# Graph attention on one core: two rounds of scores back to back, softmax factors applied to the values, first bank of scores copied by ScalarE

**Trace summary.** The page is one execution under the profiler, slowest core; times in us unless marked ns, Lnnn a source line. Parts: engine busy times, 40 slices in busy tenths (PEclk is TensorE's granted clock), DMA queues, the critical chain, the costliest instruction groups (busy, mean ns, idle before and its releaser), DMA issues. The chain is left out here.

```text
span 1708.5 us, 45986 instructions
## 1 busy us (share of the span) xinstructions
PE 1697.7 (99%) x14385; PEld 1385.0 (81%) x14385; DVE 1632.1 (96%) x5814; ACT 1368.4 (80%) x5137; POOL 961.3 (56%) x1513
## 2 busy tenths in 40 slices
PE   9999999999999999999999999999999999999998
PEld 8888888888888888888888888888888888888876
DVE  8999999999999999999999999999999999999998
ACT  8878787788778877888788878887888788877876
POOL 3255556556565565555655655556556555565554
PEclk9999999999999999999999999999999999999999
DMA  7777777778777777778777777787777787777776
GB/s 243 205 214 213 231 236 223 227 217 236 222 220 229 232 218 224 226 214 242 216 228 225 227 230 219 217 240 224 228 219 230 223 230 225 231 219 228 216 219 191
DMA packets 275764, 382.61 MB, mean 224 GB/s; under 512 B 25152, under 2 KB 156480, under 8 KB 275392
## 3 DMA queue, kind: packets, MB, share of 16 engines
q1 hardware_dynamic: 275376, 379.42, 75.8%
q10 hardware_dynamic: 144, 0.26, 0.1%
HBM read 212.86 MB, written 166.72 MB: 222 GB/s over the span
## 5 line engine op out<-in xcount | busy, mean ns | idle before, releaser
L920 ACT ACTIVATE e_sb<-neg_a,neg_max 128x128 f32<-128x128 f32 x2048 | 793.1, 391 | 178.5 <-DVE neg_max L1110 178.5
L1110 DVE CUSTOM_DVE_ANT_0 neg_a<-ps_s,adj_sb 128x128 f32<-128x128 f32 x2048 | 440.7, 287 | 8.1 <-PE ps_s L713 6.3
L578 PE MATMUL ps_w<-xt_hi,w_lo 128*128 128x512 f32 x1012 | 409.3, 404 | 0.0
L579 PE MATMUL ps_w<-xt_lo,w_hi 128*128 128x512 f32 x1012 | 396.3, 392 | 0.0
L920 ACT ACTIVATION_READ_ACCUMULATOR e_sb<-neg_a,neg_max 128x1 f32 x2048 | 388.9, 190 | 0.0
L1166 DVE STREAM_TRANSPOSE e_b<-e_sb 128x1024 f32<-128x1024 f32 x254 | 316.3, 1245 | 27.3 <-DVE e_sb L1156 0.9
L1156 DVE SCALAR_TENSOR_TENSOR e_sb<-e_sb,r_inv 128x1024 f32<-128x1024 f32 x256 | 317.5, 1240 | 7.9 <-DVE r_inv L1150 0.2
L1118 DVE TENSOR_REDUCE neg_min<-neg_a 128x16 f32<-128x2048 f32 x128 | 292.6, 2286 | 4.4
L440 POOL TENSOR_TENSOR o_lo<-o_sb,o_hi 128x512 fp32r<-128x512 f32 x126 | 163.2, 1295 | 214.4 <-ACT o_sb L837 206.1
L581 PE MATMUL ps_w<-xt_hi,w_hi 128*128 128x512 f32 x1012 | 271.2, 390 | 0.0
L578 PEld LDWEIGHTS ps_w<-xt_hi,w_lo 128*128 128x128 f32 x1012 | 189.7, 187 | 57.2 <-issue 12.5
(11 more groups left out here) (137 smaller groups left out, 2779.6 us busy)
## 6 DMA issues: line engine op xcount, KB each, us to landing
blocks<-e_b SPq DMA_DIRECT2D x1016, 128.0 KB, 2.2
e_t<-blocks SPq DMA_DIRECT2D x126, 1024.0 KB, 7.3
x_sb<-x SPq DMA_DIRECT2D x121, 256.0 KB, 4.9
out<-x_sb SPq DMA_DIRECT2D x121, 256.0 KB, 3.4
xt_raw<-xt SPq DMA_DIRECT2D x120, 256.0 KB, 5.0
adj_sb<-adj SPq DMA_DIRECT2D x32, 256.0 KB, 5.2
neg_a<-xt SPq DMA_DIRECT2D x4, 256.0 KB, 4.9
v_sb<-wv SPq DMA_DIRECT2D x4, 256.0 KB, 6.8
```

The source lines that it names most:

```text
L578: pe.matmul(out, lhs_lo(c), rhs_hi(c), start=(c == 0), stop=False)
L579: pe.matmul(out, lhs_hi(c), rhs_lo(c), start=False, stop=False)
L920: last = act.activation(e_sb[:, i, h, :], neg_a[:, i, h, :], ACT.Exp, scale=-1.0, bias=neg_max[:, i, h:h + 1], accum_out=sums[:, i, h:h + 1])
L1110: last = dve.tensor_tensor_reduce(out=neg_a[:, i, h, :], in0=ps_s[h][:, i * NODES:(i + 1) * NODES], in1=adj_sb[:, g % PAIR, i, :], scale=- ...
```

**Starting point.**

| what | value |
|---|---|
| measured time, median of 3 (lowest to highest) | 1710.56 us (1709.97 to 1710.89) |
| span of the profiled execution | 1708.5 us |
| TensorE matmul busy | 1697.7 us (99%), 14385 instructions |
| VectorE busy | 1632.1 us (96%) |
| ScalarE busy | 1368.4 us (80%) |
| GpSimd busy | 961.3 us (56%) |
| mean granted TensorE clock | 0.998 |
| main DMA queue, share of 16 engines | 75.8% |
| ScalarE copy of 128x512 from PSUM, mean | 598 ns |
| VectorE statistics of 128x512, mean | 694 ns |

**Computes.**

```python
q, k, v = (split_heads(x @ W.T) for W in (Wq, Wk, Wv))
a = jnp.einsum('bhnd,bhmd->bhnm', q, k) * D ** (-0.5) + (adj + adj)[:, None]
row_nonzero = jnp.any(a != 0, axis=-1, keepdims=True)
a = jnp.where(row_nonzero, a, -jnp.inf)
p = jax.nn.softmax(a, axis=-1)
p = jnp.where(jnp.isnan(p), 0.0, p)
o = jnp.einsum('bhnm,bhmd->bhnd', p, v)
out = layernorm(x + merge_heads(o) @ Wo.T)
```

**Change tried.** Rounds 0 to 123 are taken in pairs; the last four keep the old form. TensorE makes the scores of both rounds of a pair one after the other, into the two halves of PSUM, then the values of two earlier rounds, and then the pair's eight products, in the half of the pair's first scores as VectorE empties it. The first bank of those scores is copied to SBUF by ScalarE (`head_out`), and VectorE takes it last, from the copy. The exponentials are no longer divided by their sums: the factors are transposed, stored, loaded again spread over the partitions (`save_factors`, `move_factors`), and VectorE multiplies the values by them when it empties their bank into SBUF (`scale_values`), from where ScalarE makes the high part. The second copy of the values by ScalarE falls away. Bias and exponentials now share one buffer, of which there are two.

```diff
+def products(s):
+
+    if s < 0:
+        return BEFORE
+    g = s // 2
+    if s == 0:
+        return [("k", 0, 2), ("q", 0, 2), ("k", 0, 3), ("q", 0, 3)] + [("v", 0, i) for i in range(GG)]
+    if s % 2:
+        a, b, to, of = 0, 1, g + 1, g - 1
     else:
-        plan = PLAN[t]
-    return [(kind, g + ahead, index) for kind, index, ahead in plan]
+        a, b, to, of = 2, 3, g, g - 2
+    todo = [("k", to, a), ("q", to, a), ("k", to, b), ("q", to, b), ("v", to, a), ("o", of, a), ("o", of, b), ("v", to, b)]
+    return [p for p in todo if p[1] >= 0]
...
+def bank_plan():
+
+
+    place, before = {}, {}
+    for n, use in enumerate(BEFORE):
+        place[use], before[use] = (1, n), None
+    for s in range(SUPERS):
+        uses = [("values", p, 0) for p in valued(s)] + products(s)
+        if s == SUPERS - 1:
+            for f in range(SINGLE, PHASES):
+                uses += [("values", p, 0) for p in late_valued(f)] + late_products(f)
+            uses += [("o", GROUPS - 1, i) for i in (0, 2, 3)] + [("values", LAST - 1, 0)]
+        for n, use in enumerate(uses):
+            place[use] = (s % 2, n % BANKS)
+            before[use] = uses[n - BANKS] if n >= BANKS else ("scores", 2 * s, n)
...
+def score_set(f):
+
+    return 0 if f >= SINGLE else (f // 2 + f) % 2
...
+            def save_factors(f):
+
+                sp.wait_ge(factors_turned, f + 1)
+                if f > 1:
+                    sp.wait_ge(factors_moved[f % PAIR], 16 * TH * (f // PAIR))
+                to = factors_d[f % PAIR].rearrange("r (b j) -> r b j", b=BLOCKS)
+                for b in range(BLOCKS):
+                    sp.dma_start(to[:, b], r_t[BLOCK * b:BLOCK * b + GG * TH, f % PAIR, :]
+                                 ).then_inc(factors_saved[f % PAIR], 16)
+
+            def move_factors(f):
+
+                sp.wait_ge(factors_saved[f % PAIR], 16 * BLOCKS * (f // PAIR + 1))
+                if f > 1:
+                    sp.wait_ge(scaled, f - 1)
+                for h in range(TH):
+                    row = factors_d[f % PAIR, GG * h:GG * (h + 1)].rearrange("r n -> (r n)")
+                    sp.dma_start(r_sb[HD * h:HD * (h + 1), f % PAIR, :],
+                                 row.unsqueeze(0).to_broadcast([HD, GG * NODES])).then_inc(factors_moved[f % PAIR], 16)
...
+            def wait_emptied(use):
+
+                kind, g, index = use
+                if kind == "scores" and index == 0:
+                    pe.wait_ge(head_copied, g // 2 + 1)
+                elif kind == "scores":
+                    pe.wait_ge(biased, GG * g + index)
+                elif kind == "values" and g < SINGLE:
+                    pe.wait_ge(scaled, g + 1)
...
             def scores(f):
+
+                pe.wait_ge(q_copied, f + 1)
+                if f % 2 and f < SINGLE:
+                    if f > 1:
+                        wait_emptied(products(f // 2 - 1)[-1])
+                elif f:
                     pe.wait_ge(biased, GG * f)
-                else:
-                    pe.wait_ge(first_q_copied, 1)
                 slot = f % TILES % 2
+                to = ps[score_set(f)]
...
+            product("k", 0, 1)
+            product("q", 0, 1)
+            for s in range(SUPERS):
+                scores(2 * s)
+                scores(2 * s + 1)
+                for p in valued(s):
+                    values(p, range(GG), values_bank(p))
+                for kind, g, index in products(s):
+                    product(kind, g, index)
...
+            def head_out(f):
+
+                if f:
+                    act.wait_ge(biased, GG * (f - 1))
+                act.wait_ge(scores_done, f + 1)
+                copy(s_sb[:, :], ps[score_set(f)][0][:, :]).then_inc(head_copied, 1)
...
+                act.wait_ge(min_done, 2 * f + i // 2 + 1)
+                e = e_sb[f % PAIR]
+                for h in range(TH):
+                    last = act.activation(e[:, i, h, :], e[:, i, h, :], ACT.Exp, scale=-1.0,
+                                          bias=neg_max[:, f % PAIR, i, h:h + 1], accum_out=sums[:, f % PAIR, i, h:h + 1])
...
+                    act.wait_ge(scaled, f + 1)
+                    copy(o_hi[:, slot, :], o_sb[:, f % PAIR, :]).then_inc(o_hi_done, 1)
+                    return
...
+                    take_nth(s - 1, len(products(s - 1)) - 1)
+                head_out(2 * s)
+                if s:
+                    exps(2 * s - 1, 2)
+                    exps(2 * s - 1, 3)
+                chunk_hi(chunk(s, 0))
+                if s == 0:
+                    staged_hi(1, 0)
+                    staged_hi(1, 1)
+                exps(2 * s, 0)
+                take_nth(s, 0)
+                for p in valued(s):
+                    values_hi(p)
+                if s == 0:
+                    staged_hi(1, 2)
+                    staged_hi(1, 3)
+                exps(2 * s, 1)
+                take_nth(s, 1)
+                exps(2 * s, 2)
+                take_nth(s, 2)
+                exps(2 * s, 3)
+                take_nth(s, 3)
+                chunk_hi(chunk(s, 1))
+                exps(2 * s + 1, 0)
+                if s == 1:
                     weight_hi("o")
-                else:
-                    normalise(f - O_LAG - 2)
-                chunk_hi(late_chunk(f))
-                for s in range(2, len(slots(f))):
-                    if slots(f)[s][0] != "o" or s < len(slots(f)) - 1:
-                        take(f, s)
-
+                ready = outputs(s - 1)
+                for n in range(4, len(products(s)) - 1):
+                    take_nth(s, n)
+                    if n == 4:
+                        if ready:
+                            normalise(ready[0])
+                        exps(2 * s + 1, 1)
+                    if n == 5 and ready:
...
+                for h in (0, 1, 2, 3) if f % 2 else (1, 2, 3, 0):
+                    copied = f % 2 == 0 and h == 0
+                    if copied:
+                        dve.wait_ge(head_copied, f // 2 + 1)
+                    for i in range(GG):
+                        last = bias_block(f, i, h, e_sb[f % PAIR], s_sb if copied else None)
+                    last.then_inc(biased, 1)
...
+            def turn_factors(f):
+
+                if f > 1:
+                    dve.wait_ge(factors_saved[f % PAIR], 16 * BLOCKS * (f // PAIR))
+                dve.wait_ge(r_done, f + 1)
+                dve.transpose(r_t[:, f % PAIR, :], r_plain[:, f % PAIR, :]).then_inc(factors_turned, 1)
+
+            def scale_values(f):
+
+                if f > 1:
+                    dve.wait_ge(o_lo_done, f - 1)
+                dve.wait_ge(values_done, f + 1)
+                dve.wait_ge(factors_moved[f % PAIR], 16 * TH * (f // PAIR + 1))
+                dve.scalar_tensor_tensor(out=o_sb[:, f % PAIR, :], in0=values_bank(f)[:, :], scalar=BIG,
+                                         in1=r_sb[:, f % PAIR, :], op0=ALU.min, op1=ALU.mult).then_inc(scaled, 1)
...
+                b, a, former = 2 * s, 2 * s + 1, 2 * s - 1
+                bias(b)
+                smallest(b, 0)
+                smallest(b, 1)
+                if s == 0:
+                    for c in range(CH - 1):
+                        dve.wait_ge(wv_hi_done, c + 1)
+                        rest(w_lo[:, WEIGHT["v"], c, :], w_stage["v"][:, c], w_hi[:, WEIGHT["v"], c, :]
+                             ).then_inc(wv_lo_done, 1)
+                if s > 1:
+                    scale_values(b - 4)
+                largest(b)
+                if s > 1:
+                    scale_values(a - 4)
+                any_nonzero(b)
+                if s:
+                    reciprocals(former)
+                    turn_blocks(former, 0)
+                    row_factors(former)
+                    turn_blocks(former, 1)
+                    turn_factors(former)
+                for n in outputs(s - 1):
+                    stats(n)
+                for n in outputs(s - 1):
+                    means(n)
+                bias(a)
+                smallest(a, 0)
+                smallest(a, 1)
+                reciprocals(b)
+                largest(a)
+                turn_blocks(b, 0)
+                row_factors(b)
+                any_nonzero(a)
+                turn_blocks(b, 1)
+                turn_factors(b)
+                if s % 2:
+                    double_adj(s // 2 + 1)
```

More of the change, by code:

```diff
@@ L83, in count, with late_products, outputs @@
+def late_products(f):
+    g = GROUPS - 1
+    return {SINGLE: [("k", g, 2), ("q", g, 2), ("v", g, 2), ("o", g - 2, 2)],
+            SINGLE + 1: [("k", g, 3), ("q", g, 3), ("v", g, 3), ("o", g - 2, 3)],
+            SINGLE + 2: [("o", g - 1, i) for i in range(GG)],
+            LAST: []}[f]
+def outputs(s):
+    return [GG * g + index for kind, g, index in products(s) if kind == "o"] if s >= 0 else []
 def count(kind, g, index):
     return GG * g + index + 1
[L87 to L91, removed]
@@ L94, in bank_uses, with valued, late_valued @@
[L94 to L102, removed]
```

(309 more changed lines are left out.)

366 lines of the change are left out of this document (145 added, 221 removed), and 7 rows, old and new, of tables (FIRST_PLAN, PLAN).

**After the run.** New time over old: 1.0059, so slower.

The changed kernel takes 1720.58 us (median; 1720.13 to 1720.94) against 1710.4 us of the kernel before: ratio 1.0059, 95% interval 1.0045 to 1.0073. The span of its profiled execution is 1718.3 us, 9.8 us more than before.

A forecast was written before the change was run, and what follows sets the result against it. The prediction took TensorE to bound the kernel: 1710.6 us, less 12.4 for turns between scores and products, plus 5 for both ends, gives about 1703 us, with a range of 1693 to 1719.

The forecast's parts named there:

- TensorE bounds the kernel: Whole kernel: TensorE's matmuls are busy for 1697.7 of 1708.5 us and wait for almost nothing; VectorE's 96% is not the limit.
- the division taken from VectorE buys nothing by itself: VectorE, off the path: four divisions of 1.24 us go per two rounds, giving about 4 us of slack per pair, no time.
- lets both rounds' scores be read in time: In each pair: VectorE's slack of about 4 us out of 26 lets the scores of both rounds be read in time.
- The gain per pair: TensorE's turns around the scores: one pair of turns goes per two rounds, 0.08 + 0.12 = 0.20 us, times 62, about 12.4 us.
- The wait that was judged closest: Values' bank inside a pair: ScalarE's copy ends at 1.84 us, values are due at 2.20; 0.3 us in hand, no loss.
- The danger named as strongest: ScalarE copies late in each pair: TensorE waits 0.4 us, 25 us in all, giving 1728 us; slower by over 0.2%: chance 0.20.
- 5 us for both ends: First and last rounds: estimated loss of 5 us from few early products, q and k products before first scores, inherited transposes.

**Why the prediction was wrong.**

**The main cause.** The kernel became slower because TensorE, which has no time to spare, waits at the beginning and in the last four rounds, and these ends lose more than the pairs in between gain. Dividing the two traces at the scores of round 6 and of round 124, the middle gained 26.2 us, the head lost 6.2 and the tail 29.8: +9.8 us in the profiled spans, and 1710.4 to 1720.6 us in the measured times. The waits make most of the 36.0 us that the ends lose: 10.1 us more at the head and 18.7 us more in the tail (20.2 against 1.5), and the lower clock around them some 8.4 us. More than half of the ends' loss is a matter of order alone: with one chunk's low part moved ahead on GpSimd the kernel took 1712.6 us, with three changes of order in the last four rounds 1708.5, and with all of them 1700.5 us, 20.1 us less than the changed kernel and 0.57% faster than the kernel before, with not one operation added or taken away.

**TensorE bounds the kernel, and the division taken from VectorE buys nothing by itself: right.** VectorE's busy time fell from 1632.1 to 1324.3 us. Between 600 and 1400 us it now waits 169.8 us for scores, 5.5 us in a pair, and before it waited 3.8 us. The same light VectorE with the second scores put back behind two products took 1801.3 us. That it lets both rounds' scores be read in time, as the prediction also said, fits with VectorE waiting in every pair, but no run put the division back.

**The gain per pair, said to be 0.20 us from one turn before and one behind the scores, 12.4 us in all: right in kind, half in size.** It is 0.43 us, 25.4 us over the 59 pairs of the middle. The turns are half of it, 0.09 + 0.13 us, about the 0.20 of the forecast. The other 0.21 us is that the scores of two rounds in a row take 1.99 us, while one round's take 1.10 each; the rows before showed only single ones, and the sum took twice 1.10 for granted.

**The wait that was judged closest, ScalarE's copy of the first bank before the values: right.** In a pair the copy runs from 871.83 to 872.43, 1.90 us behind the start of the scores at 870.53, and the values start at 872.52 without a wait. The forecast had 1.84 and 2.20; as the scores turned out shorter, 0.1 us was in hand and not 0.3. With the second scores put back behind two products and so not covering the copy, TensorE waits some 0.8 us for it in each pair. The danger named as strongest, that ScalarE's fixed order makes TensorE wait in every pair, did not come about.

**The term that failed: 5 us for both ends.** They cost 36.0 us, and with the gain as measured 5 us would have given some 1689 us. The 5 us were not worked out from anything. The reasons given for them were VectorE's work and the number of products, and not the queues; only one of them, the transposes that the first single round takes over from the last pair, has a part in a wait that was seen, the one for round 123. The step left out two things:

- Chains of waits through queues that keep their order. At the head the exponentials of round 1 could be loaded only behind the load of a chunk, which waited 9.3 us for GpSimd; TensorE stood still for 6.96 us. Two waits for ScalarE's copies, 1.77 and 1.34 us, are the rest of the head's 10.1 us. In the tail TensorE waited 5.96 us for the blocks of round 123 and 7.35 + 1.92 us for a copy that hung on an addition, which hung on the load of a row of x, which hung on the store of the row before it. All waits behind 1620 us make 20.2 us.
- TensorE's clock. Near the end of the 5.96 us of standing still the granted clock fell to 0.50, from 1644.50 to 1651.25 us, and a matmul of 512 columns followed the one before at 0.43 us in place of 0.23: the level of 1.2 GHz in place of 2.4. The Trainium skill, in "TensorE: Matmul & The Clock Gate", section "Wait — 56ns, not 53.3ns?", gives 426.7 ns from start to start at the lower clock for 512 columns, and the trace agrees; the 215.7 ns that it gives for the full clock are less than the 227 ns measured here (2.72 us for 12 matmuls), by which the sums go. From the busy time at 0.50, the lower clock cost an estimated 1.8 us at the head and 6.6 us in the tail.

Work also moved from one end to the other: up to round 6 TensorE makes one product and two rounds' values fewer than before, 2.72 + 1.9 = 4.6 us, and the tail makes them. That is no part of the 36.0 us, but it says how the two ends share them. With an estimated 1.1 us that the three pairs ahead of round 6 gain (three times 0.22 for turns, twice 0.21 for scores in a row), the head comes to 10.1 + 1.8 - 4.6 - 1.1 = 6.2 us (6.2 measured) and the tail to 18.7 + 6.6 + 4.6 = 29.9 us (29.8).

**What stays open.** With all the orders changed the last part still takes 84.2 us against 66.4 before. Of these 17.8 us, 4.6 are the work that moved, 8.9 are waits and some 4.6 the lower clock (18.1 in all). Whether another order would remove these waits too, or the pairs' coarser steps make them, no run shows. Of the wait for round 123's blocks the one change in the queue's order took only a third (5.96 to 3.97 us, and 1.8 us of the time).

**What to carry to other kernels.**

When a loop's steady part is regrouped on an engine that is full, the gain per pass can be read off the starts of its instructions, but the price lies where the new loop begins and hands over: follow each queue with a fixed order through the first and the last passes, and ask what a load stands behind and what that waits for. A gain of 0.43 us in each of 60 passes is gone with a few waits of 6 us at the ends, and each such wait costs more than its length when the clock falls behind it. Short work made back to back can also be the cover for a copy that the next step needs.

**What had not been expected of the hardware.**

- Two rounds of 32 short float32 matmuls in a row take 1.99 us, two single rounds 2.20, as if each run of them had a cost of about 0.2 us whatever its length. That is an estimate from these two lengths; longer runs were not tried.
- The lower clock came with waits of 6.96, 5.96, 2.63 and 7.35 us. Behind the last the same 32 score matmuls took 2.02 us (1689.01 to the values at 1691.03) in place of 1.10. The same wait does not always bring it: in two kernels whose heads are the same, TensorE waits 1.77 and 1.78 us ahead of 65 us, and the granted clock between 66 and 72 us is 0.72 in one and 1.00 in the other, which starts the scores of round 6 1.6 us earlier.
- One more stream of small transfers (992 more DMAs, 413.01 MB in place of 379.42 in the main queue) left the main queue's share of the DMA engines where it was, 75.4% against 75.8%. Single kinds of transfer moved both ways: the median from issue to landing went from 2.2 to 2.6 us for the saved blocks and from 4.9 to 6.0 us for the rows of x, and from 7.3 to 6.3 us for the loaded blocks.
